# VectorE's own semaphore: counted up through a step and taken back once, in place of at each wait

### Which function is being tuned?

```python
xn = layernorm(x)
edge_index = stack([src, dst])
x = x + gnn(xn, edge_index, ...) + mixer(xn, ...)
x = x + lstm_part(layernorm(x), ...)

# gnn, per edge: a softmax over the edges of one target
mx = segment_max(scores, tgt);  ex = exp(scores - mx[tgt])
agg = segment_sum(h_src * (ex / segment_sum(ex, tgt))[:, None], tgt)

# mixer, four times
h = layernorm(x) * g1 + b1
q, k, v = softmax(h @ Wq * c, over a head), softmax(h @ Wk * c, over nodes), h @ Wv
x = x + (q @ (k.T @ v)) @ Wo + bo
x = x + gelu((layernorm(x) * g2 + b2) @ W1 + b1) @ W2 + b2
```

### What was edited?

`up()` counts, while the program is built, the increments of `s_dve` in a step, and gives the count to wait for. `settled` wraps a step and puts one decrement by the whole count behind it. The same is done for all waits of VectorE within the steps of passes A, B and C and for the two units ahead of them: 5 decrements go from a usual step of A, 18 from one of B, 21 from one of C, and one is added to each. The waits stay where they were. Instructions outside the steps are left as they are.

```diff
+                ups = [0]
+                def up():
+                    ups[0] += 1
+                    return ups[0]
+                def spent():
+                    n, ups[0] = ups[0], 0
+                    return n
+                def settled(dve, step):
+                    def run(*a, **k):
+                        step(*a, **k)
+                        dve.sem_inc(s_dve, -spent())
+                    return run
...
                     dve.tensor_copy(emax[:, s, f:f + 1], emax[:, o, UC:UC + 1]).then_inc(s_dve, 1)
-                    dve.wait_ge(s_dve, 1)
-                    dve.sem_inc(s_dve, -1)
+                    dve.wait_ge(s_dve, up())
...
                     for j in range(n):
                         before = ecar[:] if j == 0 else eb[s][:, j - 1, 0:D]
                         dve.scalar_tensor_tensor(eb[s][:, j, 0:D], before, exb[:, s, j:j + 1], eb[s][:, j, 0:D], ALU.mult, ALU.add).then_inc(s_dve, 1)
-                        dve.wait_ge(s_dve, 1)
-                        dve.sem_inc(s_dve, -1)
+                        dve.wait_ge(s_dve, up())
...
                     a = dve.tensor_tensor(tile_of(y, s * 2, 2), tile_of(y, s * 2, 2), p_o[0:R, :], ALU.add)
                     a.then_inc(s_dve, 1)
-                    dve.wait_ge(s_dve, 1)
-                    dve.sem_inc(s_dve, -1)
+                    dve.wait_ge(s_dve, up())
...
                     for place in AHEAD:
                         edge_max(dve, place)
                         edge_sum(dve, place)
+                        dve.sem_inc(s_dve, -spent())
...
-                        steps(dve, pass_a)
+                        steps(dve, settled(dve, pass_a))
...
-                        steps(dve, pass_b)
+                        steps(dve, settled(dve, pass_b))
...
-                        steps(dve, pass_c)
+                        steps(dve, settled(dve, pass_c))
```

### What does the profiler show before the change?

How to read it: one execution, slowest core, us unless ns; L and a number is a source line. 1 busy time by engine, 2 the same in 40 slices (tenths; PEclk the granted TensorE clock), 3 DMA queues, 4 the chain that set the end, 5 groups by cost and what they waited for, 6 DMA issues and landing times. The chain is left out here.

```text
span 15818.4 us, 1973085 instructions
## 1 busy us (share of the span) xinstructions
PE 12963.0 (82%) x904808; PEld 11460.8 (72%) x904808; DVE 7102.6 (45%) x46491; ACT 6999.9 (44%) x42423; POOL 2772.8 (18%) x4549
## 2 busy tenths in 40 slices
PE   3586675776613899999999999999999999999998
PEld 2465564655503788888888888888888888888886
DVE  4655656556534333333333333333333333333335
ACT  2363453634410344444444444444444444444443
POOL 4472653726510000000000000000000000000000
PEclk7788888887857999999999999999999999999998
DMA  3252442424411000000000000000000000000000
GB/s 76 83 152 65 130 126 79 149 67 127 124 25 64 24 2 2 2 2 2 2 2 2 2 2 2 2 2 2 2 2 2 2 2 2 2 2 2 2 2 18
DMA packets 672943, 542.58 MB, mean 34 GB/s; under 512 B 537533, under 2 KB 588743, under 8 KB 660554
## 3 DMA queue, kind: packets, MB, share of 16 engines
q1 hardware_dynamic: 450530, 316.56, 6.9%
q0 software_dynamic: 221600, 223.50, 5.8%
q10 hardware_dynamic: 674, 0.93, 0.0%
HBM read 286.57 MB, written 252.14 MB: 34 GB/s over the span
## 5 line engine op out<-in xcount | busy, mean ns | idle before, releaser
L1446 PE MATMUL p_g<-ring,wh 128*32 128x16 f32 x800000 | 8204.4, 186 | 696.3 <-DVE ring L1545 592.4
L1446 PEld LDWEIGHTS p_g<-ring,wh 128*32 128x32 f32 x800000 | 7592.1, 109 | 1471.5 <-DVE ring L1545 1151.3
L1487 ACT ACTIVATE cell<-p_g 128x3 f32<-128x3 f32 x12500 | 2173.7, 174 | 5562.0 <-PE p_g L1446 5562.0
L1539 DVE CUSTOM_DVE_ANT_1 cj<-cell 128x4 f32<-128x4 f32 x12500 | 2044.4, 164 | 5660.3 <-ACT cell L1487 5660.3
L1490 ACT ACTIVATE tc<-cell 128x1 f32<-128x1 f32 x12500 | 2481.7, 199 | 0.0
L1545 DVE SCALAR_TENSOR_TENSOR ring<-og,tc 128x1 f32<-128x1 f32 x12500 | 1999.9, 160 | 773.3 <-ACT og L1492 2.1
L1580 POOL COPY hist<-ring 128x6 f32 x2501 | 471.7, 189 | 10447.5 <-POOLq L1579 10447.5
L402 POOL DMA_INDIRECT eb<-node_tab,eidx x1650 | 2063.0, 1250 | 626.6 <-issue 445.3
L1492 ACT ACTIVATE og<-p_g 128x1 f32<-128x1 f32 x12500 | 2046.9, 170 | 2.3 <-PE p_g L1446 2.0
L1420 PE MATMUL p_g<-xq,idn 128*32 128x24 f32 (+3 forms) x80032 | 1614.6, 189 | 60.0 <-PEq L1433 15.3
L1420 PEld LDWEIGHTS p_g<-xq,idn 128*32 128x32 f32 x80032 | 1254.6, 110 | 231.9 <-issue 15.4
(11 more groups left out here) (218 smaller groups left out, 7530.4 us busy)
## 6 DMA issues: line engine op xcount, KB each, us to landing
edge_tab<-eb SPq DMA_DIRECT2D x96, 1391.1 KB
edge_tab<-eb SPq DMA_DIRECT2D x96, 758.8 KB
eb<-node_tab,eidx POOLq DMA_INDIRECT x1650, 5.5
xp_tab<-xo SPq DMA_DIRECT2D x50, 500.0 KB, 2.6
xq<-xp_tab SPq DMA_DIRECT2D x1251, 8.0 KB, 1.7
xq<-xp_tab SPq DMA_DIRECT2D x1250, 12.0 KB, 1.7
x<-w_in SPq DMA_DIRECT2D x8, 1024.0 KB
hr<-node_tab SPq DMA_DIRECT2D x50, 126.0 KB
```

The costliest lines, as they stand in the source:

```text
L1446: m = pe.matmul(to[32 * q:32 * q + 32], wh[:, k, D * q + 32 * c:D * q + 32 * c + 32], ring[:, (s - 1) % TS, k:k + 1].broadcast_to([128, w] ...
L1487: act.activation(cell[:, s, k, 0:6:2], gate_at(h, u, k)[:, :, 0], ACT.Tanh).then_inc(l_s[k], 1)
L1539: dve.tensor_tensor_reduce(cj[:, k, :].rearrange("p (a b) -> p a b", a=2), cell[:, s, k, 0:4].rearrange("p (a b) -> p a b", a=2), cell[:, ...
```

### How long did it take before?

| what | value |
|---|---|
| profiled execution: time, span | 15820.17 us, 15818.4 us |
| VectorE busy in the span | 7102.6 us (45%) |
| VectorE busy from 1480 to 1820 us (mostly pass B) | 245.88 of 340 us |
| VectorE, GpSimd busy from 1820 to 2240 us (mostly pass C) | 240.24, 308.62 of 420 us |
| the semaphore instruction behind a running sum (L455), 1650 times | 21 ns each |
| GpSimd's copy of a unit's indices in pass C (L398) starts at | 2911.70, 2929.66, 2947.18 us |
| one indirect DMA, and the gap before the next (pass C) | 1.21 us, 0.30 us |
| GpSimd's idle time in front of L398 (its wait for a free slot) | 1266.4 us in 115 of 194 units |
| VectorE's idle time until gathered rows have landed (L411) | 326.1 us in 40 of 194 units |

### Did it help?

Change in run time: -1.5%.

With the change the kernel takes 15581.21 us (median of four runs, 15577.48 to 15587.09) against 15824.42 us for the kernel before (median of four runs): a ratio of 0.985, 95% interval 0.9837 to 0.9862. That is 243 us less by the medians. The profiled execution's span fell by 233 us, from 15818.4 to 15585.2 us.

What follows compares the result with a forecast made beforehand. VectorE was taken to bound pass B and GpSimd's gathers pass C, with the recurrent stage untouched. About 170 us in B, near 28 us in A and some 2 us at each C end make about 200 us: 15635 us, range 15565 to 15755.

Steps and rivals of the forecast that it cites:

- The price of one decrement: VectorE, where it sets the pace: each removed decrement gives about 0.10 us, from hand-overs of 0.14 us and 0.04 us.
- The forecast's reading: VectorE's waits on itself: a semaphore instruction takes one back, and only then can the next operation be issued.
- Pass B: Attention pass reading queries, bound by VectorE: 18 x 0.10 us, about 1.8 us a step, about 170 us over four layers.
- The step of 13.05 us: Recurrence of a VectorE step in the query-reading pass before the change, expected to become 11.2 us.
- That GpSimd would keep ahead at 11.2 us: Query-reading pass: GpSimd needs about 10 us for a six-row unit, against a changed step of 11.2 us.
- Pass A: Three removed decrements between context update and transposes, TensorE idling 0.38 us: up to 0.3 us a step, near 28 us.
- Pass C: 21 decrements go, but GpSimd's gathers, 17.5 to 18 us a unit, set the pace: some 2 us at each pass's end.
- The opposite case: Hand-over is VectorE's own drain, added decrement costs 0.14 us in 300 steps: 15870 us; chance of slower 0.02.

### Why was the prediction right?

The main cause is a shorter hand-over between VectorE's own dependent instructions in the pass that reads the queries (B), the one pass of the mixer where VectorE alone sets the pace: with the counted waits in pass B alone the kernel took 15626 us against 15826 us, 200 of the 243 us of the whole change.

**The price of one decrement.** The forecast took 0.10 us for it, from two places of the kernel before: 0.14 us between dependent instructions where a decrement follows the wait, 0.04 us in the output stage where none does. Measured in pass B's running sums it is 0.150 us before and 0.036 us after, 0.11 us. Not every hand-over comes down that far: the scan behind the one-column copy that opens a unit started 0.36 us after it before and starts 0.23 us after it now. The saving is of the same size there; what the rest is was not looked into. The forecast's reading, that the next operation is only issued behind the semaphore instruction, held: when each wait in pass B was followed by an increment of a semaphore nobody waits for, with the awaited count still growing, the gap was 0.148 us and pass B took 310 us a layer again. With another kind of instruction, or with the increment ahead of the wait, no run was made. The semaphore instruction's own duration in the trace is 21 ns; the price is five times that, and can be read only from the gap between the operations. The Trainium skill's page "Perfetto Trace Analysis", sections "Sequencer-only Instruction" and "DVE / Act Engine Instruction", describes such a mechanism: a sequencer-only instruction holds the sequencer through its wait, and the next one is decoded behind it, while a compute instruction is decoded and put into a wait queue ahead of its semaphores. By that, decoding would move under the wait, and the three gaps (0.150, 0.036, 0.148 us) agree; no run here times the decoding itself.

**Pass B.** Predicted was 18 x 0.10 us in 96 steps, about 170 us; the traces show 186.2 us. The step kept 17 of the 18 gains, since the one decrement at its end stays: 17 x 0.11 us x 96 is 180 us. In the second layer's pass B VectorE's idle time fell from 77 to 31 us, which is nearly the whole 46.7 us that the pass got shorter. The term was slightly too small because the price was, in part made up by counting 18. The step of 13.05 us from which the forecast worked out 11.2 us was longer than the mean of 12.76 us; the changed step takes 10.8 us. That GpSimd would keep ahead at 11.2 us held at 10.8 us as well: VectorE has no wait for gathered rows in the second layer's pass B of either kernel.

**Pass A** (keys and values). Predicted was near 28 us, up to 0.3 us a step, since three decrements lie between VectorE's context update and the transposes for which TensorE idles 0.38 us; it gave 24.5 us. That TensorE's idle time there would shrink was right, the count was not: the last of the three stood at the step's end, where the added decrement now stands, so two were saved, 2 x 0.11 us. TensorE's idle time ahead of the transposes, which recurs every four steps, fell from 0.82, 0.50, 0.38 and 0.38 us to 0.46, 0.29, 0.15 and 0.15 us: by 0.21 to 0.23 us in three steps, which is the two, and by 0.36 us in the fourth, for a reason that was not looked into. The excess of the fourth step made up for part of the wrong count by luck.

**Pass C** (the feed-forward). Predicted was next to nothing, some 8 us, though the largest number of decrements goes there, because GpSimd's gathers set the pace. It gave 13.5 us in the traces, from 0.6 to 8.4 us a layer, and counted waits in pass C alone gave a ratio of 0.9992 (0.9983 to 1.0002). The outcome was right and the reason incomplete: there are two bounds. With pass C alone counted, VectorE's waits grew by 110 us for gathered rows and by 104 us for TensorE's product. With 5 of 11 gathers of each unit left out in both kernels, the change still gave 246 us and not the 430 us that VectorE's savings in pass C would have added, because TensorE's matmuls then run without a gap, 14.1 us a step. Average busy times don't show this: in the second layer's pass C with its ends, before the change, VectorE was busy 271 us and TensorE 390 us of 488 us, as the wait for rows comes in a few long pieces and TensorE is full between them (steps of 14.1 us among others of up to 24.4 us).

**What the sum left out.** The stretch between passes A and B and the two units ahead of the first layer gave 4.5 and 2.9 us. The forecast of about 200 us, 15635 us, was some 40 to 50 us short of the measured gain: by these terms (7 us), pass B (16 us), pass C (5 us), less 4 us by which pass A fell short, by rounding its own sum of 206 us down, and the difference between the medians (243 us) and the profiled spans (233 us).

**The opposite case**, that the hand-over is VectorE's own drain and the added decrement costs 0.14 us a step, did not come: the decrement at a step's end stands where the last wait's decrement stood before, and the idle time in front of the first instruction of pass B's next step is 8.2 us in 24 steps after and 8.0 us before. Where a step ended in two more semaphore instructions, in the run with the increments put in, it was 12.4 us: such an instruction at a step's end does cost some 0.09 us, and the change only moves the one that was there. The Trainium skill's page "VectorE: DVE Perf Modes", section "The DRAIN you can't avoid", says of a chain of copies that a semaphore after each costs nothing extra. For a bare counted wait the 0.036 us here come near that. With a semaphore instruction behind the wait the gap was 0.150 us.

### What carries over to other kernels?

An engine that waits for its own result should have no semaphore instruction between the wait and the operation that needs it: let the count grow, and take it back once where another engine is waited for anyway. The gain counts only where that engine sets the pace: look for the pass in which it hardly waits for others, and multiply there; where it has long waits, find what fills the time between them too: in pass C, with fewer gathers, the next bound was 14.10 us a step where the kernel before already ran at 14.19 us. A price such as 0.11 us is read from the gaps of two places in the same trace, one with the instruction and one without, not from the duration of the instruction's own row.

### What did the runs show of the hardware beyond that?

A wait for gathered rows costs TensorE more than its length. In pass C of the changed kernel TensorE idled 6.49 us ahead of a step, and its 32 matmuls then took 9.58 us where the same 32 take 7.07 us in a step without such a wait (timeline of TensorE):

```profile
1786.11 1.06 PE L563 MATMUL p_t<-idn,z_m 125*128 125x125 f32 x4 [6.49 <-PEq L560]
1786.97 9.58 PE L754 MATMUL p_o<-x 128*125 128x256 f32 x32
...
1803.58 7.07 PE L754 MATMUL p_o<-x 128*125 128x256 f32 x32
```

The stretches of these two groups (busy us and count of each engine, then the granted clock, the DMA share and GB/s):

```profile
1787.00:1796.00 9.00, 9.00 (x32) 7.45 (x32) 6.28 (x17) 7.02 (x15) 7.32 (x6) 0.72 0.57 179
1803.60:1810.40 6.80, 6.80 (x34) 5.93 (x33) 0.00 (x0) 1.58 (x4) 5.58 (x5) 1.00 0.58 175
```

Behind the idle time the granted clock was 0.72 over the stretch, a mix of the 1.2 and the 2.4 GHz levels, and 1.00 in the other. That is 2.5 us more for the same matmuls.
